# Opening gathers in groups of eight, with the opening's loads, turns and head products in another order

**Trace summary.** How to read it: one execution, slowest core, us unless ns; L and a number is a source line. 1 busy time by engine, 2 the same in 40 slices (tenths; PEclk the granted TensorE clock), 3 DMA queues, 4 the chain that set the end, 5 groups by cost and what they waited for, 6 DMA issues and landing times.

```text
span 1083.1 us, 14260 instructions
## 1 busy us (share of the span) xinstructions
PE 1062.6 (98%) x4850; PEld 504.9 (47%) x4850; DVE 745.6 (69%) x1159; ACT 517.9 (48%) x754; POOL 324.8 (30%) x340
## 2 busy tenths in 40 slices
PE   7899999999999999999999999999999999999998
PEld 6644444444445444444445444444444444444444
DVE  4888776765867586666867767667676857666553
ACT  2675444454555454434554554345554544444432
POOL 7550345625410065533440045552450000000000
PEclk8999999999999999999999999999999999999999
DMA  8510010000101011000101001000010101000001
GB/s 233 113 20 0 2 32 3 2 1 2 32 1 40 2 14 22 2 2 2 15 18 40 1 5 32 2 2 1 2 31 1 39 1 30 1 0 0 1 1 39
DMA packets 31546, 21.26 MB, mean 20 GB/s; under 512 B 20121, under 2 KB 24305, under 8 KB 31483
## 3 DMA queue, kind: packets, MB, share of 16 engines
q1 hardware_dynamic: 20423, 18.74, 5.9%
q0 software_dynamic: 9984, 1.12, 2.7%
q10 hardware_dynamic: 1076, 0.57, 0.2%
HBM read 9.92 MB, written 4.19 MB: 13 GB/s over the span
## 4 chain that ended last, share of the span: by engine, by line
PE 87%; DVE 6%; issue 2%; ACT 2%; SPq 1%; DMA 1%; ACTq 0%; DVEq 0%
PE acc L1391 50%; PE acc L1382 27%; PE acc L1376 5%; PE aux L1503 2%; PE acc L1227 1%; SPq L452 1%; DVE neg_part L1047 1%; DVE gates L1074 1%; DVE h_full L1121 1%; DMA w_t<-in_L_rec_b 1%; PE aux L1313 1%; DVE h_part L1122 1%; PE aux L1348 1%; ACT gates L774 1%; DMA x_in<-conv_hi 0%
## 5 line engine op out<-in xcount | busy, mean ns | idle before, releaser
L1391 PE MATMUL acc<-h_part,wh 128*128 128x512 f16 (+1 forms) x2688 | 656.1, 380 | 1.6 <-DVE h_part L1125 1.6
L1391 PEld LDWEIGHTS acc<-h_part,wh 128*128 128x128 f16 x2688 | 245.2, 98 | 321.5 <-issue 55.3
L1382 PE MATMUL acc<-h_part,wh 128*128 128x512 f16 (+1 forms) x1488 | 358.5, 379 | 0.0
L774 ACT ACTIVATE gates<-acc,gate_bias,unscale 128x512 f32<-128x512 f32 x248 | 192.0, 778 | 318.2 <-PE acc L1391 299.5
L774 ACT ACTIVATE gates<-gates,gate_bias,unscale 128x512 f32<-128x512 f32 x248 | 193.9, 811 | 147.1 <-DVE gates L1074 145.9
L1382 PEld LDWEIGHTS acc<-h_part,wh 128*128 128x128 f16 x1488 | 144.6, 98 | 177.1 <-issue 4.8
L596 POOL DMA_INDIRECT feat<-in_L_rec_region_tbl,region_idx x160 | 162.2, 1014 | 167.9 <-PE acc L1391 137.0
L1074 DVE TENSOR_TENSOR gates<-acc,emb_gates 128x512 f32<-128x512 f32 x248 | 164.6, 686 | 48.7 <-PE acc L1391 45.0
L596 POOL DMA_INDIRECT feat<-in_L_rec_poi_tbl,poi_idx x120 | 121.9, 1016 | 112.1 <-PE acc L1391 99.9
L1376 PE MATMUL acc<-x_in,wx 96*128 96x512 f32 (+1 forms) x248 | 136.8, 560 | 5.6 <-ACT gates L774 2.3
L1121 DVE TENSOR_TENSOR h_full<-gates,tanh_c 128x512 f32<-128x512 f32 x120 | 82.7, 689 | 75.3 <-ACT tanh_c L779 75.3
(11 more groups left out here) (155 smaller groups left out, 350.7 us busy)
## 6 DMA issues: line engine op xcount, KB each, us to landing
out<-y SPq DMA_DIRECT2D x16, 256.0 KB, 2.1
x_in<-conv_hi SPq DMA_DIRECT2D x56, 64.0 KB, 2.0
feat<-in_L_rec_region_tbl,region_idx POOLq DMA_INDIRECT x160, 2.4
w<-in_L_rec_W SPq DMA_DIRECT2D x2, 1024.0 KB, 9.1
w_nat<-in_L_rec_Whh SPq DMA_DIRECT2D x2, 1024.0 KB, 9.3
w<-in_L_rec_W SPq DMA_DIRECT2D x1, 2048.0 KB, 9.5
feat<-in_L_rec_poi_tbl,poi_idx POOLq DMA_INDIRECT x120, 2.4
x_in<-conv_lo SPq DMA_DIRECT2D x28, 64.0 KB, 2.1
```

What stands on the lines that cost most here:

```text
L774: nc.scalar.activation(gates[layer][:, j, g, :], source, ACT.Tanh if g == GATE_G else ACT.Sigmoid, bias=gate_bias[:, layer, m:m + 1], scal ...
L1382: mm = nc.tensor.matmul(bank, wh[:, 1, a, c, rows], h_part[0][:, s.write_slot, b, c, :], start=(c == 0 and a == b == HI), stop=(s.first an ...
L1391: mm = nc.tensor.matmul(bank, wh[:, own_w, a, c, rows], h_part[layer][:, s.read_slot, b, c, :], start=False, stop=(c == HK - 1 and a == LO))
```

**Timings so far.**

| what | value |
|---|---|
| median of three runs | 1083.95 us |
| the profiled execution's own time | 1084.91 us |
| its span | 1083.1 us |
| PE busy over the span | 1062.6 us (98%) |
| DVE, ACT, POOL busy | 745.6, 517.9, 324.8 us |
| PE busy in 0 to 40 us | 32.62 us, granted clock 0.87 |
| PE busy in 40 to 80 us | 37.47 us, granted clock 1.00 |
| PE waits for b1 before the first product of W1 and W2 | 4.13 us, until 11.07 us |
| small indices put by DVE | 17.75 us, for 0.26 us |
| embedding products (L1450) begin | 50.04 us |
| first head copy (ACT L726) | 50.65 us, for 0.59 us |
| first embedding copy of DVE (L1177) begins | 51.95 us |
| turn of steps 2 to 5 | 63.09 us, for 0.60 us |

**Computes.**

```python
rp = jnp.concatenate([region_tbl[region_idx], poi_tbl[poi_idx]], -1)
nv = jnp.concatenate([rp @ W_rp + b_rp, coords @ W_co + b_co], -1)
conv = jax.nn.elu(lax.conv_general_dilated(nv, conv_w, (1,), 'VALID', dimension_numbers=('NWC', 'WIO', 'NWC')) + conv_b)
emb = jnp.tanh(jnp.concatenate([car_tbl[car_idx], week_tbl[week_idx], time_tbl[time_idx]], -1))
x = jnp.concatenate([conv, jnp.broadcast_to(emb[:, None, :], conv.shape[:2] + (27,))], -1)
h = _lstm_layer(x, Wih0, Whh0, bih0, bhh0)
h = _lstm_layer(h, Wih1, Whh1, bih1, bhh1)
last = h[:, -1, :]
return ((last @ W1 + b1) @ W2 + b2) @ W3 + b3
```

**Patch.**

- The wait of the opening gathers: before, step 2 waits until step 0 has landed and step 3 until step 1 has; now step 2 waits until both steps 0 and 1 have landed, and step 3 for nothing. Before, the embeddings of groups 0 and 1 wait for steps 0 and 2, those of groups 2 and 3 for steps 1 and 3; now all eight come after all four steps.
- W1 is loaded from the queue of SyncE, the region indices from that of ScalarE, and b1 ahead of the small indices.
- The first turn of steps goes to another PSUM bank, the fourth block of the first weight turn as well, and their waits change with them.
- The copy of the first head product, in two parts on ACT and DVE, moves into the embedding copies; the addition of the head bias moves behind the first cell.
- The turn of steps 2 to 5 stands between the halves of the second head product, not behind it, and goes to a bank of `aux`.

```diff
--- before.py
+++ after.py
@@ -414,7 +414,7 @@
         QUARTERS = [(k, q) for k in range(HK) for q in range(2)]
         WX_BANKS = (0, 1, 3, 2)
         SPREAD_BANKS = (0, 1, 3, 2, 0)
-        WH_BANKS = ((0, 1, 2, 1), (2, 0, 1, 3), (2, 0, 1, 3))
+        WH_BANKS = ((0, 1, 2, 0), (2, 0, 1, 3), (2, 0, 1, 3))
 
         acc_read = (gate_sum, gate_act[1])
         head_bank = (acc[:, 2, :], aux[:, 1, :])
@@ -471,7 +471,7 @@
             def rows_of(k, begin, end):
                 return d[k].rearrange("(g p) t -> p g t", p=P)[:, begin:end, :]
 
-            load(idx_raw["region"][:, 0:GR, :], rows_of("r_region_idx", 0, GR), first_idx_in)
+            load(w1_nat[:, :, :], d["W1"].rearrange("(a p) n -> p a n", p=P), w1_in)
             w2_rows = d["W2"].rearrange("(k p) n -> p k n", p=P)
 
             def load_w2(half):
@@ -631,13 +631,14 @@
 
                     pool.wait_ge(idx_ready, 1)
                     for t in range(PAIR_WIN):
-                        if t >= 2:
-                            pool.wait_ge(rows_first_in[t % 2], GR * DMA)
+                        if t == 2:
+                            for even_odd in range(2):
+                                pool.wait_ge(rows_first_in[even_odd], GR * DMA)
                         gather_steps(t, t + 1, False, rows_first_in[t % 2])
                     pool.wait_ge(small_put, 1)
-                    for g in range(0, GR, 2):
-                        pool.wait_ge(rows_first_in[g // 2], 2 * GR * DMA)
-                        gather_emb(g, g + 2)
+                    for even_odd in range(2):
+                        pool.wait_ge(rows_first_in[even_odd], 2 * GR * DMA)
+                    gather_emb(0, GR)
                     copy_emb()
                     for t in range(PAIR_WIN, T):
                         landed = rows_in[0 if t < WIN else 1]
@@ -670,11 +671,12 @@
                 act.dma_start(out, src, allow_slow_non_contiguous=True).then_inc(loaded, DMA)
 
             nc.scalar.preload_act_table(ACT.Sigmoid)
-            load(w1_nat[:, :, :], d["W1"].rearrange("(a p) n -> p a n", p=P), w1_in)
+            load(idx_raw["region"][:, 0:GR, :], d["r_region_idx"].rearrange("(g p) t -> p g t", p=P)[:, 0:GR, :],
+                 first_idx_in)
+            load(w1_t[:, :, H], d["b1"].rearrange("(k p) -> p k", p=P), b1_in)
             act.wait_ge(small_zeroed, 1)
             for k, at in (("car", CAR_AT), ("time", TIME_AT), ("week", DAY_AT)):
                 load(small_raw[at:at + NB * GR, :], d[f"r_{k}_idx"].rearrange("(g p) -> g p", p=P), small_idx_in)
-            load(w1_t[:, :, H], d["b1"].rearrange("(k p) -> p k", p=P), b1_in)
             load(poi_flat[:, :], d["r_poi_idx"][0:NCOL, :].rearrange("b t -> (b t)").rearrange("(r n) -> r n", n=NCOL),
                  poi_flat_in)
             for side in range(SIDES):
@@ -798,22 +800,23 @@
                            coords[:, 0:GR, :].rearrange("p g (t c) -> p g t c", c=2)).then_inc(coords_first_put, 1)
             put_wx_hi()
             put_wh_hi(0, 0, 3)
-            put_turned(feat_t[0:KP, 0, :], aux[0:KP, 0, :], first_turned, 1, first_turned_put)
+            put_turned(feat_t[0:KP, 0, :], acc[0:KP, 1, :], first_turned, 1, first_turned_put)
             put_wh_hi(0, 3, 4)
             elu_parts(0, slice(0, HALF))
             scale_rows(1)
             put_wh_hi(1)
             emb_tanhs(0, acc[:, 0, :])
-            put_head_hi(0)
             for i in range(0, M, 2):
+                if i == 4:
+                    put_head_hi(0)
                 j, g, bank = EMB_FIRST[i]
                 act.wait_ge(emb_gates_acc, i + 1)
                 nc.scalar.copy(emb_gates[:, g * HK + j, :], aux[:, bank, :]).then_inc(emb_gates_put, 2)
             act.wait_ge(bias_ready, 1)
             first, *others = opening_cells(STEPS)
             cell_acts(first)
+            put_turned(feat_t[0:KP, 1, :], aux[0:KP, 2, :], turned[0], 1, turned_put[0])
             put_head_hi(1)
-            put_turned(feat_t[0:KP, 1, :], acc[0:KP, 0, :], turned[0], 1, turned_put[0])
             elu_parts(1, slice(0, HALF))
             scale_rows(2)
             second, *others = others
@@ -1169,15 +1172,16 @@
             elu(0, slice(0, HALF), (0, slice(0, HALF)), ())
             put_wh_lo(1)
             split_emb(0)
-            put_head_lo(0)
-            add_head_bias()
             for i in range(1, M, 2):
+                if i == 5:
+                    put_head_lo(0)
                 j, g, bank = EMB_FIRST[i]
                 dve.wait_ge(emb_gates_acc, i + 1)
                 nc.vector.tensor_copy(emb_gates[:, g * HK + j, :], aux[:, bank, :]).then_inc(emb_gates_odd_put, 1)
             first, second, third, fourth, fifth = opening_cells(STEPS)
             dve.wait_ge(emb_gates_odd_put, M // 2)
             cell(first)
+            add_head_bias()
             put_head_lo(1)
             elu(1, slice(0, HALF), (0, slice(HALF, NCOL)), ())
             cell(second)
@@ -1370,8 +1374,6 @@
                         else:
                             before_layer, before_end = s.before
                             pe.wait_ge(acc_read[before_layer], before_end + (place - 3))
-                            if s.follows_opening and place == HK:
-                                pe.wait_ge(turned_put[0], 1)
                         if layer == 0:
                             mm = nc.tensor.matmul(bank, wx[:, rows], x_in[:, s.t, :], start=True, stop=s.first)
                         else:
@@ -1427,14 +1429,14 @@
                 pe.wait_ge(rows_first_in[even_odd], 2 * GR * DMA)
             pe.wait_ge(poi_put, SIDES)
             pe.wait_ge(coords_first_put, 1)
-            pe.wait_ge(wh_lo_put, 1)
-            turn_steps(aux[:, 0, :], 0, PAIR_WIN, first_turned)
-            turn_wh(0, [(wh_lo_put, 2)], begin=3)
+            pe.wait_ge(w12_put, K2)
+            turn_steps(acc[:, 1, :], 0, PAIR_WIN, first_turned)
+            turn_wh(0, [(wh_lo_put, 1)], begin=3)
             pe.wait_ge(first_turned_put, 1)
             pe.wait_ge(wx_lo_put, 3)
             conv_pair(0)
             product_head(0, 0, K2 // 2)
-            turn_wh(1, [(wh_lo_put, 3), (first_turned_put, 1), (wh_lo_put, 4), (relu_done, 1)])
+            turn_wh(1, [(wh_lo_put, 3), (wh_lo_put, 4), (wh_lo_put, 2), (relu_done, 1)])
             pe.wait_ge(emb_copied, 1)
             turn_emb(acc[:, 0, :])
             product_head(0, K2 // 2, K2)
@@ -1451,10 +1453,11 @@
                                  start=True, stop=True).then_inc(emb_gates_acc, 1)
             first, second, *others = opening_cells(STEPS)
             cell(first)
-            product_head(1)
+            product_head(1, 0, K2 // 2)
             pe.wait_ge(rows_in[0], rows_count(0, 0))
-            pe.wait_ge(gate_sum, 5)
-            turn_steps(acc[:, 0, :], PAIR, PAIR_WIN, turned[0])
+            pe.wait_ge(emb_gates_put, M)
+            turn_steps(aux[:, 2, :], PAIR, PAIR_WIN, turned[0])
+            product_head(1, K2 // 2, K2)
             pe.wait_ge(turned_put[0], 1)
             pe.wait_ge(emb_gates_odd_put, M // 2)
             conv_pair(1)
```

**Effect.** Run time stayed within half a per cent, up by 0.11%.

The changed kernel takes 1084.51 us (median), the kernel before 1083.39 us in the same comparison: a ratio of 1.0011, with a 95% interval of 1.0006 to 1.0016. It is slower by 0.1%, which is inside the 0.3% that the forecast called the same. The profiled execution of the changed kernel took 1085.63 us, that of the kernel before 1084.91 us: both are over a microsecond slower than the median of their kernel, so a difference between the two profiles is not yet a difference of the kernels. One further execution of the changed kernel, at a granted clock of 0.654, took 1584.29 us and is left out of the ratio.

A forecast was written before the change was run, and what follows sets the result against it. TensorE was taken to bound the whole span, but to wait for others in the opening; the first cell 0.7 us late and a wait for rows put the second conv pair 1.0 us late, giving 1085.0 us, range 1081.5 to 1088.0.

The forecast's parts named there:

- late gathers: Opening gathers on GpSimd: 7 us late before the embeddings, so their turn and products on TensorE run 1.3 us later.
- the slow landing: Wait for the last opening gather: with the LSTM weights streaming, it costs the embeddings about 6 us.
- The gathers' times: Opening on GpSimd: step 2 begins at 19.2 us, the embeddings at 35, the turn of the embeddings at about 47.9.
- the other side of the forecast: Opening: landings of 2.5 us each, embedding turn not late, earlier turn and freed copies win 2 to 3 us: 1081.5 us.
- The embedding copies: Copies ahead of the first cell: they no longer stand behind the head copy, which takes 0.6 us.
- b1 earlier: Start of TensorE: b1 lands earlier, but the small indices at 18.0 us leave only 0.3 us of the gain.
- The turn of steps 2 to 5: Between the second head product's halves: waits for rows until 61.3 us, so the second conv pair starts at 65.4, 1.0 us late.
- the turn's new place: Turn of steps 2 to 5 between the head product's halves: would have won 1.3 us without the late rows.
- The rest of the kernel is moved by that: After the opening: everything behind the second conv pair shifts by the 1.0 us it loses.
- forecast losses: Opening up to the second conv pair: it starts at 65.4 us instead of 64.40, 1.0 us lost.

**Why the prediction was right, and which of its steps were not.**

**The main cause.** The forecast was a small loss from late gathers, 1085.0 us; 1084.51 us was measured, against 1083.39 before. The cause is that all embeddings now wait for all four steps, of which step 3 is itself held back by the wait ahead of step 2, so that they reach TensorE too late. In the profile of the changed kernel the last gather of step 3 took 6.83 us from issue to landing, the embedding gathers began at 36.01 us and not at 28.00, and the turn of the embeddings on TensorE waited 1.04 us and ran at 47.81 and not at 46.57. The two waits alone, put into the kernel before, gave 1084.88 us, a ratio of 1.0015 (1.0006 to 1.0024). With both put back in the changed kernel the median was 1081.91 us (ratio 1.0000, 0.9988 to 1.0012), with only the embeddings in pairs again 1081.93 us (ratio 0.9994, 0.9985 to 1.0003), both beside 1083.16 us of the kernel before. So the grouping of the embeddings behind step 3 is needed for the loss, and the other order of loads, turns and copies is not what costs. Whether the wait ahead of step 2 is needed too is not shown by a time: with it alone put back the kernel took 1083.01 us beside 1083.68 and the turn of the embeddings did not wait, but the changed kernel beside it took 1083.48 us and did not wait there either.

**How sure.** The loss is not always there. Run again in another comparison, the changed kernel took 1083.48 us (ratio 0.9998, 0.9989 to 1.0007). The profiles suggest a race between the last gather of step 3 and the 2 MB load of W3: in the profile of that second comparison the last gather of step 3 was issued at 27.85, 0.65 us ahead of the W3 load, and had landed by 31.49. With the gather issued 0.6 us behind that load, at 28.40, it took 6.83 us. Each order was seen in few profiles and no run moved the W3 load itself, so the race is the reading of eight profiles side by side and not a separate experiment. The forecast had put the slow landing down to the LSTM weights; these had landed before the W3 load was issued, since SyncE waits for the last of them.

The Trainium skill, "DMA: Bandwidth & Descriptors", section "Queues, rings and completion order", says that each DMA engine takes turns between its queues packet by packet. The traces are consistent with it: a gather landed in 6.83 us beside a 2 MB load, at a DMA share of about 1.0, and in 2.2 us at the least between 47 and 53 us of the same profile, at shares of 0.18 to 0.28. How the packets alternated no run here shows.

**The gathers' times: right, in the first profile.** Step 2 was put at 19.2 us and came at 19.65; the embeddings at 35 and came at 36.01; the turn of the embeddings at 47.9 and came at 47.81. That the landing of step 3 could also be short was the other side of the forecast (1081.5 us), and the changed kernel's second profile is such an execution: 1079.5 us of span, with embeddings that began at 31.49.

**The embedding copies, forecast to win 0.6 us: they won nothing.** The head copy on ScalarE, which was taken from ahead of them, had run while TensorE was still on the first embedding product: it began at 50.65 us, and the copy of that product at 51.13, 1.09 us behind the start of the products; in the changed kernel that distance is 1.21 us. There the head copy stands between the embedding copies: VectorE copies two, waits 0.47 us, takes its part of the head, and copies two more. The embedding products were 1.30 us late (51.34 for 50.04), the sums of the first cell 1.52 us (56.07 for 54.55). The move cost about 0.2 us.

**b1 earlier, forecast to win 0.3 us: it is a draw of the clock.** TensorE began the first product of W1 and W2 2.2 us earlier (8.88 for 11.07) and then waited for the small indices, as foreseen, until 16.91. What was not foreseen is the granted clock behind that wait: it was 0.50 at 18 to 20 us and 16 matmuls took 5.20 us. In the second execution the clock was 1.00 there, behind a wait of 1.87 us, and the same 16 took 3.75 us. Of the six profiles with the new order of loads, four took 5.20 to 5.43 us for them and two 3.75 us. The turn of the input weights on TensorE began at 33.64 and at 31.84 us in the two, and at 33.27 us before: 0.4 us lost or 1.4 us won by the same code. Where the embeddings are late even the gain is lost, as TensorE then stands and waits for them.

The Trainium skill, "TensorE: Matmul & The Clock Gate", section "What's actually happening", calls the number of slow matmuls at the start of a kernel variable from run to run. Here the same is seen 17 us into the kernel, which the page does not speak of: 5.20 and 3.75 us for the same 16 matmuls.

**The turn of steps 2 to 5, forecast to wait for its rows: it didn't.** Step 5 had landed by 61.69 us, where the next gather began, nearly as forecast, but TensorE came to the turn only at 62.88, since the half product ahead of it took 5.29 us at the low clock and not 3.60. With products that nobody reads put into TensorE's idle time ahead of it, that half took 3.60 us, and the turn followed it at 60.73 with no wait either. So 1.7 of the 2.44 us by which the second conv pair was late in that profile are the clock. Less these the conv pair would stand at about 65.15, an estimate, near the 65.4 of the forecast: the rows that were forecast to be waited for were there just as TensorE would have come. The low clock doesn't set the median, since with the idle time filled the kernel took 1085.03 us (ratio 1.0018, 1.0009 to 1.0027). It may well make the slow end of the range: 7 of 34 executions of the changed kernel had a mean granted clock of 0.994 or less and took 1084.85 to 1086.3 us, where none of the 56 of the kernel before in the two later comparisons did. Run again it was 1 of 11, with the new order and other waits 3 of 34, with the idle time filled none of 11, which is too few to call it cured. The gain from the turn's new place was real: with both waits put back the second head product began 1.56 us earlier than in the kernel before (54.66 for 56.22) and the conv pair 2.34 us earlier (62.06 for 64.40), so 0.8 us of it is the new place. The forecast had it at 1.3.

**"The rest of the kernel is moved by that": only to within a microsecond or so.** The delay of 2.44 us was 1.82 at the first cell that reads the second chunk and 0.74 at the same cell of the last batch. Timeline of PE in the kernel before:

```profile
...
157.66 0.49 PE L1376 MATMUL acc<-x_in,wx 96*128 x1 [0.69 <-DMA x_in<-conv_hi]
...
918.36 0.50 PE L1376 MATMUL acc<-x_in,wx 96*128 x1 [0.35 <-DMA x_in<-conv_hi]
...
```

and in the changed kernel:

```profile
...
159.48 0.49 PE L1378 MATMUL acc<-x_in,wx 96*128 x1 [0.16 <-issue]
...
919.10 0.50 PE L1378 MATMUL acc<-x_in,wx 96*128 x1 [0.19 <-DMA x_in<-conv_hi]
...
```

Waits for the inputs of the cell were shorter where TensorE came later: 0.69 us before and 0.16 after, then 0.35 and 0.19. These differences are as large between executions of other variants, with 0.69 us in one and 0.17 in another at the first of these places, so they say more of the two profiles than of the change. From the second conv pair to the end the eight profiles took 1016.96 to 1018.70 us, the kernel before the longest: an opening that is later by a microsecond can't be read off a single span. The sum of forecast losses (1.0 us) came out near the measured one (1.1 us) in part by luck, because errors met: a wait for rows that didn't come, and gains that were smaller or hung on the clock.

**What to carry to other kernels.**

In this kernel a wait on a gather cost 2.7 or 6.7 us, it seems by what else was in the DMA queues when the gather was issued. Before grouping gathers, look at which large load goes out beside the last one of a group, and keep what the tensor engine needs next from waiting for it. Issuing the embeddings while step 3 was landing kept them on time with the same wait ahead of step 2. When a change is worth a microsecond, compare two executions of the same code first: here the same kernel had spans of 1083.8 and 1079.5 us.

**What the runs showed of the hardware that was not expected.**

- The same code at the same place ran at the granted clock of 0.50 or 1.00 after a wait of nearly the same length (1.77 us and 1.87 us): 5.20 and 3.75 us for 16 matmuls. In four further profiles with the same order of loads it was 5.42, 5.42 and 5.43 us after 2.03, 3.42 and 3.41 us, and 3.75 us after 1.94 us.
- The clock fell to 0.50 at 58 us in one execution, after idle times of 1.04, 0.37 and 1.19 us in 10 us; with idle times of 2.21, 0.24, 0.41 and 0.57 us, where only the two waits of the kernel before were changed, it did not.
- A gather of 128 rows took from 2.2 to 6.8 us from issue to landing, in one execution of the changed kernel and within 25 us.
